# Weight load in two transfers ahead of the statistics, spreads in four banks, and the key bias as rows of the scaled weights

## The edit

The zeroing of `pack_w` comes first on VectorE. The weights arrive in two transfers: the columns before `pr` (semaphore `w_loaded`), then the rest (`v_loaded`). The order of the head changes: P and the spreads come before H, R3 moves from bank A0 to C1. H makes 96 rows only, and a new matmul B writes the remaining 32 rows of the same bank from the folded bias; `uh` and `ul` scale them with the others, and `ul` subtracts over 33 rows in place of 32. Each G loses its two-pass bias matmul. The fillers are set anew. From `V1` on, the order is the old one but for two fillers: Z1 before `S1.0` is gone, and one stands before `O2.1`. The diff, whole:

```diff
--- before.py
+++ after.py
@@ -112,30 +112,31 @@
 W_ROWS = C + 1
 W_COLS, W_WIDTH = columns((("lq3", ROWS), ("lq", VALS), ("rk", GCOLS), ("lv", VALS), ("rp", C), ("pr", WCOLS), ("t1", ROWS),
                            ("gd", STACK), ("beta", 2), ("gamma1", 1)))
+W_FIRST = W_COLS["pr"].start
 T_COLS, T_WIDTH = columns((("two", 2 * (TURN + 1)), ("one", TURN + 1), ("gamma1", 1)))
 NPROBS, NO = 4, 2
 
 BANKS = {"A": (0, 1), "B": (2, 3), "C": (4, 5), "A0": (0,), "A1": (1,), "B0": (2,), "B1": (3,), "C0": (4,), "C1": (5,),
          "T": (6,), "O": (7,)}
 PE_PLAN = (
-    "Z20:O N:A0 H:A1 R0:B0 R1:B1 R2:C0 P:T R3:A0 Z3:O W:T Z1:O G1:A1 G3:A0 G0:C1 S0.1:B G2:C0 S0.0:A G4:C1 S2.1:B "
-    "V1:T M0:A0 V0:O X0.1:A S1.1:B X0.0:C Z1:O S1.0:A O0.1:O S2.0:B M1:T S3.0:C O0.0:O M2:T X1.1:A X1.0:B S3.1:C "
-    "T0:T O1.1:O O1.0:O X2.1:A K0:B T1:T X2.0:C M3:A0 O2.1:O K1:B X3.0:C S4.0:A S5.0:B O2.0:O X3.1:C T2:T O3.0:O "
-    "O3.1:O M4:C0 K2:A T3:T M5:C1 X4.0:B S6.0:A X5.0:C Z5:O K3:B O4.0:O S8.0:A M6:C0 S7.0:B O5.0:O M8:T X6.0:C "
-    "S9.0:A T4:T Z1:O X8.0:B M7:T Z1:O S10.0:C O6.0:O X7.0:A S10.1:B T5:T M9:C0 O8.0:O X9.0:A M10:B0 T6:T O7.0:O "
-    "T8:T X10.1:C O9.0:O X10.0:A T7:T O10.1:O T9:T O10.0:O T10:T "
+    "Z21:O N:A0 P:T R0:B0 R1:B1 Z2:O R2:C0 R3:C1 H:A1 B:A1 Z6:O G1:A0 Z1:O G0:C0 Z1:O W:T S0.1:B G3:C1 Z2:O "
+    "S0.0:A Z1:O G2:C0 Z2:O G4:C1 S2.1:B V1:T M0:A0 V0:O X0.1:A S1.1:B X0.0:C S1.0:A O0.1:O S2.0:B M1:T S3.0:C "
+    "O0.0:O M2:T X1.1:A X1.0:B S3.1:C T0:T O1.1:O O1.0:O X2.1:A K0:B T1:T X2.0:C M3:A0 Z1:O O2.1:O K1:B X3.0:C "
+    "S4.0:A S5.0:B O2.0:O X3.1:C T2:T O3.0:O O3.1:O M4:C0 K2:A T3:T M5:C1 X4.0:B S6.0:A X5.0:C Z5:O K3:B O4.0:O "
+    "S8.0:A M6:C0 S7.0:B O5.0:O M8:T X6.0:C S9.0:A T4:T Z1:O X8.0:B M7:T Z1:O S10.0:C O6.0:O X7.0:A S10.1:B T5:T "
+    "M9:C0 O8.0:O X9.0:A M10:B0 T6:T O7.0:O T8:T X10.1:C O9.0:O X10.0:A T7:T O10.1:O T9:T O10.0:O T10:T "
 ).split()
 ACT_ORDER = (
-    "h i r1 t p r3 r2 w g1 g3 g0 g2 g4 m0 v0 x0.1 x0.0 m1 o0 m2 x1.1 x1.0 o1 x2.1 k0 x2.0 m3 k1 x3.0 o2 x3.1 o3 "
+    "h i p r0 r1 t r3 g1 g0 w g3 g2 g4 m0 v0 x0.1 x0.0 m1 o0 m2 x1.1 x1.0 o1 x2.1 k0 x2.0 m3 k1 x3.0 o2 x3.1 o3 "
     "m4 k2 m5 x4.0 x5.0 k3 o4 m6 o5 a8 m8 x6.0 x8.0 m7 a7 o6 x7.0 m9 a9 o8 x9.0 m10 o7 x10.1 o9 x10.0 o10 "
 ).split()
 DVE_ORDER = (
-    "bn wz ag msq lo sq ve nm r0 G t0 uh ul wl l1 l3 l0 s0.1 s0.0 l2 s2.1 l4 v1 s1.1 s1.0 s2.0 s3.0 s3.1 e0 f0 h0 "
+    "wz bn ag msq lo sq ve nm r2 G uh ul t0 l1 l0 wl s0.1 l3 s0.0 l2 s2.1 l4 v1 s1.1 s1.0 s2.0 s3.0 s3.1 e0 f0 h0 "
     "d0 y0 q0 e1 f1 h1 d1 q1 y1 s4.0 s5.0 e2 f2 n5 h2 d2 n4 y2 q2 e3 f3 h3 d3 s6.0 n6 q3 y3 s8.0 c8 s7.0 c7 i4 "
     "s9.0 s10.0 c9 s10.1 n10 i5 i6 u8 e8 w8 u7 e7 w7 u9 e9 w9 e10 w10 "
 ).split()
 POOL_ORDER = (
-    "ones one half tok tok1 one1 pad1 rstd pr turn "
+    "ones one half tok tok1 rstd pr turn one1 pad1 "
 ).split()
 STORED = tuple(int(s[1:]) for s in DVE_ORDER if s[0] == "w" and s[1:].isdigit())
 
@@ -215,6 +216,7 @@
         a_loaded = sem("a_loaded")
         i_loaded = sem("i_loaded")
         w_loaded = sem("w_loaded")
+        v_loaded = sem("v_loaded")
         t_loaded = sem("t_loaded")
         out_stored = sem("out_stored")
         pe_done = sem("pe_done")
@@ -308,7 +310,7 @@
                 return ((act_done, act_at("p")),)
             if kind == "N":
                 return ((dve_done, max(dve_at("sq"), dve_at("nm"), dve_at("ve"))),)
-            if kind == "H":
+            if kind in "HB":
                 return ((dve_done, dve_at("ul")),)
             if kind == "W":
                 return ((dve_done, dve_at("wl")),)
@@ -324,7 +326,7 @@
             return [s for s in found if not same_slot(s, PE_ORDER[at])]
 
         def same_slot(s, r):
-            return s[0] == r[0] == "X" and where(s) == where(r)
+            return s[0] == r[0] == "X" and where(s) == where(r) or (s, r) == ("H", "B")
 
         def last_turn_read(j):
             if JOBS[j][0] == 0:
@@ -358,7 +360,8 @@
             sp.dma_start(xq[:, :], x_in).then_inc(x_loaded, 16)
             sp.dma_start(pack_a[:, :], a_in).then_inc(a_loaded, 16)
             sp.wait_ge(dve_done, dve_at("wz"))
-            sp.dma_start(pack_w[0:W_ROWS, :], w_in).then_inc(w_loaded, 16)
+            sp.dma_start(pack_w[0:W_ROWS, 0:W_FIRST], w_in[:, 0:W_FIRST]).then_inc(w_loaded, 16)
+            sp.dma_start(pack_w[0:W_ROWS, W_FIRST:W_WIDTH], w_in[:, W_FIRST:W_WIDTH]).then_inc(v_loaded, 16)
             sp.dma_start(ident[:, :], i_in).then_inc(i_loaded, 16)
             sp.dma_start(pack_t[:, :], t_in).then_inc(t_loaded, 16)
             stored = 0
@@ -389,14 +392,14 @@
                     q.run(nc.scalar.copy, strip_r[:, :], strip).then_inc(act_done, 1)
                 elif kind == "t":
 
-                    q.wait_ge(w_loaded, 16)
+                    q.wait_ge(v_loaded, 16)
                     q.wait_ge(dve_done, dve_at("nm"))
                     q.wait_ge(pool_done, pool_at("rstd"))
                     q.run(nc.scalar.activation, wt("t1")[0:C, STACK:BIAS_END], neg_mean[0:C, :].to_broadcast([C, 2]),
                           ACT.Identity, bias=wt("beta")[0:C, 0:1], scale=rstd[0:C, :]).then_inc(act_done, 1)
                 elif kind == "p":
 
-                    q.wait_ge(w_loaded, 16)
+                    q.wait_ge(v_loaded, 16)
                     q.wait_ge(pe_done, pe_at("P"))
                     q.run(nc.scalar.copy, wt("pr")[0:W_ROWS, 0:GCOLS + C], bank("P")[0:W_ROWS, 0:GCOLS + C]).then_inc(act_done, 1)
                 elif kind == "r":
@@ -506,7 +509,12 @@
                 elif kind == "H":
 
                     q.wait_ge(w_loaded, 16)
-                    q.run(nc.tensor.matmul, bank(s)[0:ROWS, 0:GCOLS], wt("lq3"), wt("rk"),
+                    q.run(nc.tensor.matmul, bank(s)[0:STACK, 0:GCOLS], wt("lq3")[:, 0:STACK], wt("rk"),
+                          start=True, stop=True).then_inc(pe_done, 1)
+                elif kind == "B":
+
+                    q.wait_ge(act_done, max(act_at("p"), act_at("t")))
+                    q.run(nc.tensor.matmul, bank("H")[STACK:ROWS, 0:GCOLS], wt("t1")[:, STACK:ROWS], wt("pr")[:, 0:GCOLS],
                           start=True, stop=True).then_inc(pe_done, 1)
                 elif kind == "W":
 
@@ -518,14 +526,11 @@
                 elif kind == "G":
                     wide = P * len(G_SPANS[j])
 
-                    q.wait_ge(act_done, max(act_at("p"), act_at("t")))
-                    q.run(nc.tensor.matmul, bank(s)[0:ROWS, 0:wide], wt("pr")[:, 0:GCOLS],
-                          wt("t1")[:, STACK:STACK + 1].to_broadcast([P, wide]), start=True, stop=False)
                     q.wait_ge(dve_done, dve_at("ul"))
                     q.wait_ge(*spread(G_SPANS[j][0] // 2))
                     q.wait_ge(pool_done, pool_at("ones"))
                     q.run(nc.tensor.matmul, bank(s)[0:ROWS, 0:wide], w_st[:, 0:GCOLS], x_st[:, tile_cols(G_SPANS[j])],
-                          start=False, stop=True).then_inc(pe_done, 1)
+                          start=True, stop=True).then_inc(pe_done, 1)
                 elif kind == "V":
 
                     for b in range(2 * j, 2 * j + 2):
@@ -716,13 +721,13 @@
 
                     q.wait_ge(dve_done, dve_at("G"))
                     q.wait_ge(pool_done, pool_at("one"))
-                    q.wait_ge(pe_done, pe_at("H"))
+                    q.wait_ge(pe_done, pe_at("B"))
                     q.run(nc.vector.tensor_scalar, w_st[:, 0:GCOLS], bank("H")[:, 0:GCOLS],
                           g_scale[:, 0:1], None, ALU.mult).then_inc(dve_done, 1)
                 elif s == "ul":
                     q.wait_ge(dve_done, dve_at("uh"))
-                    lo = w_st[G_LO, 0:GCOLS]
-                    q.run(nc.vector.scalar_tensor_tensor, out=lo, in0=bank("H")[G_LO, 0:GCOLS], scalar=g_scale[G_LO, 0:1],
+                    lo = w_st[LO_ROWS, 0:GCOLS]
+                    q.run(nc.vector.scalar_tensor_tensor, out=lo, in0=bank("H")[LO_ROWS, 0:GCOLS], scalar=g_scale[LO_ROWS, 0:1],
                           in1=lo.bitcast(F32), op0=ALU.mult, op1=ALU.subtract).then_inc(dve_done, 1)
                 elif s == "wl":
 
```

## What the kernel has to compute

```python
def layer0(x, gamma, beta, wq, bq, wk, bk, wv, bv, wp, bp):   # x: 8 x 32 x 32 x 32, fp32
    h = group_norm(x, gamma, beta)          # 8 groups of 4 channels, eps 1e-3
    q, k, v = h @ wq + bq, h @ wk + bk, h @ wv + bv
    a = softmax(q @ k.T * 32 ** -0.5)       # 1024 x 1024 for each image
    return h + (a @ v) @ wp + bp
def layer1(x, Wf, bf, Wg, bg, Wh, bh, gamma):
    q, k, v = x @ Wf + bf, x @ Wg + bg, x @ Wh + bh   # q and k 4 wide, v 32 wide
    return gamma * (softmax(q @ k.T) @ v) + x
out = layer1(layer0(x, ...), ...)
```

## The kernel as it stood

| what | value |
|---|---|
| median of 3 runs | 61.23 us (61.02 to 61.29) |
| the profiled execution's own time | 61.06 us |
| its span on the slowest core (core 2) | 59.5 us |
| spans of cores 0 to 3 | 59.4, 59.3, 59.5, 59.4 us |
| spans of cores 4 to 7 | 56.9, 57.8, 58.2, 58.1 us |
| mean granted TensorE clock, cores 0 to 3 | 0.989, 0.991, 0.934, 1.000 |
| mean granted TensorE clock, cores 4 to 7 | 1.000, 0.964, 0.971, 0.960 |
| busy on core 2 | PE 53.2, DVE 37.6, ACT 30.8, POOL 5.2 us |

### Profiler output for the unedited kernel

The page is one execution under the profiler, slowest core; times in us unless marked ns, Lnnn a source line. Parts: engine busy times, 40 slices in busy tenths (PEclk is TensorE's granted clock), DMA queues, the critical chain, the costliest instruction groups (busy, mean ns, idle before and its releaser), DMA issues.

```text
span 59.5 us, 1225 instructions; the slowest of 8 cores (56.9 to 59.5 us)
## 1 busy us (share of the span) xinstructions
PE 53.2 (89%) x478; PEld 40.3 (68%) x478; DVE 37.6 (63%) x104; ACT 30.8 (52%) x60; POOL 5.2 (9%) x14
## 2 busy tenths in 40 slices
PE   2994199999989999999999999999999999999820
PEld 1772166988876767888976788877665776877600
DVE  0078016127999989569545996697897974256730
ACT  2540016334538712791796471795359686787100
POOL 4892513000000000000000000000000000000000
PEclk9999955557999999999999999999999999999996
DMA  0411800000000000000000000000000000001111
GB/s 0 118 59 26 156 25 1 0 0 0 0 0 0 11 0 0 0 0 0 6 0 0 0 11 0 6 0 0 11 0 0 0 0 0 0 0 33 22 22 22
DMA packets 1202, 0.79 MB, mean 13 GB/s; under 512 B 651, under 2 KB 1163, under 8 KB 1196
## 3 DMA queue, kind: packets, MB, share of 16 engines
q1 hardware_dynamic: 1196, 0.70, 5.3%
HBM read 0.57 MB, written 0.13 MB: 12 GB/s over the span
## 4 chain that ended last, share of the span: by engine, by line
PE 81%; DMA 8%; DVE 5%; issue 1%; ACT 0%; DVEq 0%
PE o_ps L348 30%; PE pair_a L348 15%; PE pair_b L348 13%; PE pair_c L348 13%; PE t_ps L348 10%; DMA pack_w<-pack_w_in 4%; DMA xq<-xq_in 4%; DVE neg_max L348 2%; DVE pack_w L348 1%; DVE bn_parts L348 1%; ACT o_sb L348 0%; DVE out_sb L348 0%; DVE rec L348 0%; DVEq L166 0%; DVE moments L348 0%
## 5 line engine op out<-in xcount | busy, mean ns | idle before, releaser
L348 PE MATMUL o_ps<-probs,val 128*64 128x128 f32 x128 | 8.8, 279 | 0.0
L348 PE MATMUL o_ps<-probs,xv 128*64 128x128 f32 x128 | 8.3, 278 | 0.0
L348 PEld LDWEIGHTS o_ps<-probs,xv 128*64 128x64 f32 x128 | 6.8, 136 | 1.8 <-issue 1.5
L348 ACT ACTIVATE probs<-pair_c 128x1024 f32<-128x1024 f32 x7 | 7.2, 1024 | 1.3 <-PE pair_c L348 1.1
L348 PEld LDWEIGHTS o_ps<-probs,val 128*64 128x64 f32 x128 | 6.8, 136 | 1.4 <-issue 1.0
L348 DVE TENSOR_REDUCE neg_max<-pair_b 128x1 fp32r<-128x1024 f32 (+1 forms) x6 | 7.3, 1221 | 0.6 <-PE pair_b L348 0.6
L348 PE MATMUL o_ps<-const-bfloat16-1.0 128*128 128x256 bf16 x32 | 6.5, 350 | 1.1 <-PEq L938 1.1
L348 ACT COPY o_sb<-o_ps 128x128 f32<-128x128 f32 x11 | 2.9, 265 | 8.8 <-PE o_ps L348 8.8
L348 ACT ACTIVATE probs<-pair_a 128x1024 f32<-128x1024 f32 x6 | 6.1, 1024 | 1.3 <-PE pair_a L348 1.2
L348 PEld LDWEIGHTS o_ps<-const-bfloat16-1.0 128*128 128x128 bf16 x32 | 3.8, 126 | 2.5 <-issue 1.3
L348 DVE TENSOR_REDUCE neg_max<-pair_a 128x1 fp32r<-128x1024 f32 (+1 forms) x4 | 4.9, 1217 | 0.2 <-PE pair_a L348 0.2
(11 more groups left out here) (124 smaller groups left out, 93.8 us busy)
## 6 DMA issues: line engine op xcount, KB each, us to landing
pack_a<-pack_a_in SPq DMA_DIRECT2D x1, 129.0 KB, 2.2
xq<-xq_in SPq DMA_DIRECT2D x1, 128.0 KB, 2.2
out<-out_sb SPq DMA_DIRECT2D x4, 32.0 KB, 1.5
pack_t<-pack_t_in SPq DMA_DIRECT2D x1, 123.5 KB, 3.8
pack_w<-pack_w_in SPq DMA_DIRECT2D x1, 114.1 KB
ident<-ident_in SPq DMA_DIRECT2D x1, 64.0 KB, 2.2
```

The source lines that it names most:

```text
L348: made = operation(*operands, **options)
```

## A guess before measuring

The prediction took the late weights to bound the head; first scores at 10.2 against 13.34 us save 3.1 us, so 61.23 - 3.1 = 58.1 us. It forecast 58.2 us, between 57.2 and 60.0 us.

## Measured

New time over old: 0.9602, so faster.

The changed kernel takes 58.69 us (median of four runs, 58.54 to 58.96), against 61.16 us before (61.02 to 61.29): a ratio of 0.9602, with a 95% interval of 0.9558 to 0.9645.

What follows compares the result with a forecast made beforehand.

Steps and rivals of the forecast that it cites:

- What holds the head today is the weights.: Head: TensorE idles 1.26 us until the weights land at 7.00 us; zeroing first should land them at about 5 us.
- The cores differ before the first scores, and it moves the end one for one.: Before the first scores: cores start them at 13.34 or 10.90 us, spans differ alike, so head savings move the end equally.
- The statistics will lead, B comes at about 8.3 us, and the scores at 10.2 us.: Head: statistics, not weights, come last (rstd about 7.1 us); B follows at about 8.3, first scores at about 10.2 us.
- The five bias passes that go add almost nothing.: Behind the first scores: removing them from the G steps gains almost nothing; VectorE limits, busy 2.00 of 2.00 us.

## Review

### Why the prediction held, and which of its steps did not

The time was forecast at 58.2 us, between 57.2 and 60.0, and measured at 58.69 us. The main cause is TensorE's pace in the head of the program. Before, seven of the eight cores ran some of their matmuls there about 1.6 times as long as the fastest core (0.80 against 0.49 us for one and the same pair), and the slowest core sets the time. With eight filler matmuls added between the statistics matmul and the first one that needs the weights, and the weights left as late as they were, every core did that first one in 0.47 to 0.49 us and the kernel took 58.63 us against 60.96: the same gain as the whole change (58.69 against 61.16), from added work alone. With the change in place and only the load put back late, it took 61.21 us.

**"What holds the head today is the weights."** This is the step that failed, as a price. The wait was there, 1.26 us on core 3, but the fast core 4 waited longer, 1.38 us, and was still 2.5 us shorter. The two-pass fp32 matmul H behind the wait took 0.80 us on core 3 and 0.49 us on core 4. The prediction said that without the idle stretch all cores should hold core 4's pace, and then summed the gain as one shorter way to the first scores: 3.1 us from 13.34 to 10.2 (its sum gives 58.1, its forecast says 58.2). Of the 3.1 us, 2.4 us are the distance to core 4's 10.90 us, which is pace, and only 0.7 us a shorter way for a core at that pace. The first came about, but for 0.3 us. The second measured 0.5 us at the first scores (10.34 us on core 1 of the changed kernel, 10.86 in the timeline of core 4 before) and 0.2 us at the maxima's transpose M0 (14.25 against 14.45 us). Those 0.3 us are why "all cores" did not quite hold: on three of the eight, the fold P, the first matmul behind the statistics, still took 0.82 to 0.84 us where the others did it in 0.52 (0.67 on one).

**"The cores differ before the first scores, and it moves the end one for one."** The first half held: from M0 to the end there are 42.4 to 42.7 us on every core, before and after. One for one held only from M0 on. Between the first scores and M0, core 3 needed 3.52 us before (13.34 to 16.86), and core 2 needs 3.94 us now (10.67 to 14.61). VectorE starts its second maximum 1.77 us after the first (11.47 and 13.24), where it took 1.14 us on core 3 before (14.36 and 15.50): a low part of G3 now stands between the two in VectorE's order, and the second waits for it. The first maximum starts 0.80 us behind the first scores in place of 1.02, which makes up for 0.2 us. In all, 0.4 us of the saving are given back.

**"The statistics will lead, B comes at about 8.3 us, and the scores at 10.2 us."** The statistics came as forecast, `rstd` at 7.13 us, but they did not lead: the bias step behind them started only at 7.70 us, behind two copies of spreads on ScalarE, and the scaled weights waited for TensorE. Its fold, spreads, H and B ran from 5.89 to 8.60 us on the slowest core, core 2, and 0.3 us of that is the fold at the slow pace, 0.84 against 0.52 us. That is the larger part of the half microsecond by which the sum was short: the scaled weights end at 9.39 us in place of 9.0 and the first scores come at 10.67, while the cores that did the fold at full pace have them at 10.31 to 10.34 us. A saving of 2.67 us there (13.34 - 10.67), less the 0.4 us given back, makes 2.25 us at M0 (16.86 - 14.61). Core 2, the slowest before too, started M0 at 17.01 us; from there it is 2.40 us, beside the 2.47 us by which the medians differ and the 3.1 us of the forecast.

**"The five bias passes that go add almost nothing."** Right for the time, though two effects cancel. With them put back in each G and B taken out, the kernel took 58.72 us (ratio 0.9622, 0.9579 to 0.9665), against a ratio of 0.9602 (0.9558 to 0.9645) for the change. On two cores that did the fold at the same pace, the passes cost 0.23 us between the first scores and M0 (4.14 against 3.91 us), and the matmul B, which took their place, costs about as much ahead of them (first scores at 10.34 against 10.08 us).

**The side that the prediction did not see** is that the early weights, alone, are worth a further 1.2 us, and that the new order gives them back. With only the zeroing of the weights' tile moved ahead of the statistics, in the old order, the kernel took 57.42 us: 3.5 us under the kernel before, and 1.2 us under the one with fillers alone. (In one of its four executions a single core was 2.6 us longer than the next, and the time was 60.01 us; the cause is not known.) On its slowest core the scaled weights are begun at 7.49 us, the first scores come at 9.66 and M0 at 13.25 us. On the slowest core of the changed kernel these are 8.64, 10.67 and 14.61 us. So 1.15 us are lost ahead of the scaled weights, where the change puts the fold and the four spreads ahead of H, and B behind it; 0.21 us of it is the twenty-first filler, behind which the statistics matmul starts at 5.53 in place of 5.32 us. Behind the first scores 0.35 us more are lost (3.94 against 3.59 us), while 0.14 us are won between the scaled weights and the first scores. These are readings of two traces; the bias rows are worth nothing to the time either way, and no other part of the order was timed alone. On the changed kernel's slowest core TensorE does not wait for the weights. Core 0, whose fillers sped up early, waited 0.50 us for them and was still the shortest core, 56.5 us.

What stays open is why an idle stretch is followed by the slow pace on one core and not on another. Cores 3 and 4 of the kernel before were alike ahead of it, each with its last five fillers in 1.27 us and the statistics matmul in 0.42 us, and after 1.26 and 1.38 us of idleness one ran slowly and the other at full pace. Nor does the slow pace have to come right behind the gap. Core 5 did H and P at full pace behind an idle 1.15 us and slowed down only more than 2 us later. Its H, P and bias pass of G1 (0.39 us on core 4):

```profile
6.90 0.49 PE L348 MATMUL pair_a<-pack_w 128*128 128x128 f32 x2 [1.15 <-DMA pack_w<-pack_w_in]
...
7.73 0.52 PE L348 MATMUL t_ps<-pack_w 128*64 128x128 f32 x4
...
9.40 0.63 PE L348 MATMUL pair_a<-pack_w 128*128 128x128 f32 x2
```

With the change and a late load, core 0 was at full pace behind an idle 0.48 us and core 3 was not behind 0.63 us, while with fillers alone core 1, whose fillers had sped up early, kept it over 0.92 us. The length of the gap just ahead does not decide it alone.

### What to carry to other kernels

Compare the length of one and the same matmul across the cores before the chain of waits is priced, right behind an idle stretch and again some 2 us later: 0.80 against 0.49 us for one fp32 pair was the sign of a pace worth over 2 us here, more than the wait that stood beside it. Where a core's TensorE must wait for data early in a program, move what delays the data first, and fill what is left with matmuls that nobody reads; each was one edited line here and worth 3.5 and 2.3 us, though the first lost most of its gain in one of four executions. Time each part of a bundle alone: the largest gain of this one is found in one moved memset, and the rest of the bundle gives about a third of it back.

### What the runs showed of the hardware

The granted clock of a record does not have to show the slow pace. Windows of two cores of the kernel before, with the granted clock as the third figure from the end. Core 2:

```profile
10.00:12.00 2.00, 2.00 (x11) 1.83 (x11) 0.28 (x1) 0.89 (x3) 0.00 (x0) 0.50 0.00 0
```

Core 3:

```profile
10.00:12.00 2.00, 2.00 (x10) 1.85 (x9) 0.28 (x1) 0.99 (x4) 0.00 (x0) 1.00 0.00 0
```

One says 0.50, the lower of the two levels (1.2 GHz), and the other 1.00 (2.4 GHz), but the bias pass of G1 took 0.64 us on both cores in this window, and 0.39 us on core 4. On core 2 fillers had sped up early (20 in 3.69 us) and the level fell after an idle 1.84 us; core 3 shows no rise in its fillers (12 in 2.77 us), so its record of 1.00 is best not believed. The Trainium skill, TensorE: Matmul & The Clock Gate, section "Seeing it yourself", warns that the records of the clock gate have been seen to be unreliable; core 3's rows agree with that.

On core 5 the level is seen to fall while TensorE is busy: its granted clock is 1.00 from 8 to 9 us, 0.63 from 9 to 10 and 0.50 from 10 to 12 us, with TensorE busy all the time.

In the changed kernel the pace changes in plain sight: on core 2, P took 0.84 us at 5.89 us, as slow as core 3's with a late load (0.85 us), and from 6.66 us on a weight load of the spreads takes 0.16 us, where core 3 of the kernel before needed 0.24. The granted clock of core 2 stands at 1.00 throughout. The Trainium skill, TensorE: Matmul & The Clock Gate, section "What's actually happening", states that the default of the array's clock is the throttled one and that activity releases it. The runs agree: eight more fillers, and no other edit, took M0 on core 3 from 16.86 to 14.31 us.
